# Order of ScalarE's, VectorE's and GpSimd's queues changed in the first window of a two-layer kernel

## The chip, the core and the metric

One core of a Trainium2 chip runs the whole kernel. The metric is the device time of one execution in microseconds (us). The engines are TensorE (PE, matmuls), ScalarE (ACT), VectorE (DVE), GpSimd (POOL) and SyncE (SP), which here only issues DMAs. Each engine works through its own instructions in the order in which the program lists them and waits on semaphores for the others.

## The reference

```python
x = x + _layernorm(_L0_attn_ref(_layernorm(x), qkv_w, out_w, gate_w, norm_w))
x = x + _layernorm(_L0_ffn_ref(_layernorm(x), gate_t, up_t, down_t, gate_s, up_s, down_s))

# _L0_attn_ref: linear attention with a decay, 32 heads of 128, hidden 512
qkv = silu(hidden_states @ qkv_w.T)
scores = einsum('bhnd,bhmd->bhnm', cq, ck) * diag_decay
intra = einsum('bhnm,bhmd->bhnd', scores, cv)
inter = einsum('bhnd,bhde->bhne', cq * q_decay, kv)
kv_next = kv * block_decay + einsum('bhnd,bhne->bhde', ck * k_decay, cv)
attn = intra + inter                         # then RMS norm times norm_w
return sigmoid(hidden_states @ gate_w.T) * normed @ out_w.T

# _L0_ffn_ref: ternary weights, 512 -> 1792 -> 512
hidden = silu(x @ gate_w.T) * (x @ up_w.T)
return hidden @ down_w.T
```

The input is 2 batches of 1024 tokens with 512 values each, in float32.

## The kernel before

Attention is worked off in 32 windows, one for each pair of heads and batch: `window(w)` projects pair w and attends for pair w - 1. After them come 56 steps of the FFN. Every float32 product is made from split operands: a high part rounded to fp32r and a low part, the rest, so that three matmuls stand for one. ScalarE makes the high parts of weights (`split_hi_a`, `split_hi_s`, L867 to L878), GpSimd the low parts (`split_lo_a`, `split_lo_s`, L573 to L586).

A projection of one kind (KK, QQ, VV, GG for k, q, v and the gate) uses seven block products instead of eight, numbered 1 to 7, each of 6 matmuls of 128x512. GpSimd first combines weight blocks into four sums (`combine_weights`, four instructions, L556), VectorE combines blocks of the input (`combine_first`, blocks T_1 to T_4). TensorE makes the products in banks of PSUM, and between them the other engines take partial sums out: ScalarE `keep_s1` after product 1, VectorE `keep_s2` after 6, `keep_s3` after 5, `finish_22`, `finish_12` and `finish_21` after 7, 3 and 4. Product 2 waits for `keep_s1`, 5 for `keep_s2`, 3 for `keep_s3` and 4 for `finish_22` (L2000 to L2032). `activate` applies silu or sigmoid to the four output blocks.

The first window is written out by hand in a function `first_window` for each engine, as the input must be brought in first. Its order on TensorE (L2126 to L2156): transposes of the normalised token tiles 0 to 3 of batch 0 (`first_batch_tile`), two of eight ordinary products (`plain(0)`, `plain(1)`, 12 matmuls each), transposes of tiles 4 to 7, `plain(2)` to `plain(7)`, which give k and q of pair 0, then VV 1, VV 2, two scores, VV 6, 7, 5, 3, 4, two scores, GG 1, 2, 6, 7, 5, 3, 4. Window 1 follows with KK 1, KK 6, contributions, KK 7, KK 2, contributions, KK 5, QQ 1, KK 3, attention, KK 4.

What feeds it: VectorE takes the statistics of a tile (`tile_statistics`, L1373) and the scales (`norm_variances`, `norm_scales`); ScalarE takes the square root and normalises (`normalise`, L827). Of a transposed tile ScalarE writes the high part into `xb` (`plain_hi`, L839), VectorE the low part (`plain_lo`, L1413), and ScalarE keeps a whole copy in `xf` (`keep_plain`, L846). `plain(0)` waits for the four `plain_lo` and for GpSimd's `split_lo_plain(KK)` (L669). Of the combined blocks ScalarE writes the high part (`block_hi`, L856); the low part is VectorE's (`block_lo`, L1441) but for T_1, which is GpSimd's (L663); VV 5 waits for it.

The k of a pair is turned through memory: `turn_k` on VectorE (L1498), a write `k_write` and four reads `k_read` on SyncE (L391 to L402), `k_decay` on ScalarE (L922). The read of half s = 0 waits for the two `k_decay` of half s = 1. The v goes the same way with `v_write`, `v_read` and `turn_v` (L1506), its second read waiting for the first two `turn_v`. `decay_scores` (L1516) multiplies scores with the decay mask. SyncE loads weights one kind after another (L374 to L377), each load waiting until the kind two before has been split.

In windows 1 to 8 there is one more task: the second batch's input is normalised, turned and combined in eight pieces. `load_piece` (L990) has ScalarE issue two DMAs of 256 KB into the tile `piece`, which nothing else uses in the first window; `statistics_of_piece(0, 0)` on VectorE (L1604) waits for them and encloses `turn_v(0, 1, 0)` and `turn_v(0, 1, 1)`.

Of the kernel before, what the change touches and what calls it, by code (L numbers as in the profile page):

```python
# [125 lines left out]
def sandwich_kernel(nc, x, w_attn, w_out, norm_w, tables, w_ints, ffn_scales, down_s, out):  # L126
    ctx = ExitStack()
    with ctx:
# [426 lines left out]
        def _(pool):  # L555
# [25 lines left out]
            def split_lo_s(w, kind):  # L581
                pool.wait_ge(whi_s_done, sums_until(w, kind))
                slot = kind % 2
                pool.tensor_tensor(w_lo[slot][:, S_1:S_4 + 1], ws[:, :, :, :],  # L584
                                   w_hi[slot][:, S_1:S_4 + 1].bitcast(F32),
                                   ALU.subtract).then_inc(wlo_s_done, 1)  # L586
# [91 lines left out]
            def first_window():  # L678
                split_lo_plain(KK)
                split_lo_plain(QQ)  # L680
                combine_weights(0, VV)
                split_lo_a(0, VV)
                split_lo_s(0, VV)
                combine_weights(0, GG)
                split_lo_a(0, GG)
                block_lo(T_1, 4)
                split_lo_s(0, GG)
                pool.wait_ge(block_lo_pool, 1)
                pool.wait_ge(block_lo_dve, 3)
                query_decay(0, 0, 0)  # L690
                query_decay(0, 0, 1)
                combine_weights(1, KK)
                query_decay(0, 1, 0)
                query_decay(0, 1, 1)
                split_lo_a(1, KK)
                split_lo_s(1, KK)
                combine_weights(1, QQ)
                split_lo_s(1, QQ)
                split_lo_a(1, QQ)
# [118 lines left out]
        def _(act):  # L818
# [12 lines left out]
            def y_tile(s):  # L831
                return lambda t: y[:, (s % 2) * CH + t]
# [319 lines left out]

            def first_window():
                square_root(0)
                split_hi_plain(KK)
                normalise(y_tile(0), y_tile(0), 0)
                plain_hi(0)
                split_hi_plain(QQ)
                plain_hi(1)
                plain_hi(2)  # L1160
                square_root(1)
                plain_hi(3)
                for t in range(CH):
                    keep_plain(t)
                normalise(y_tile(1), y_tile(1), 1, range(3))
                plain_silu(0)
                normalise(y_tile(1), y_tile(1), 1, range(3, CH))
                plain_silu(1)
                plain_hi(4)
                plain_hi(5)  # L1170
                keep_plain(4)
                plain_hi(6)
                keep_plain(5)
                plain_hi(7)
                keep_plain(6)
                keep_plain(7)
                plain_silu(2)
                plain_silu(3)
                block_hi(T_2)
                block_hi(T_3)  # L1180
                plain_silu(4)
                block_hi(T_4)
                plain_silu(5)
                split_hi_a(0, VV)
                split_hi_s(0, VV)
                plain_silu(6)
                plain_silu(7)
                split_hi_a(0, GG)
                keep_s1(0, VV)
                block_hi(T_1)  # L1190
                split_hi_s(0, GG)
                activate(0, VV, OUT11)
                k_decay(0, 1, 0)
                k_decay(0, 1, 1)
                k_decay(0, 0, 0)
                k_decay(0, 0, 1)
                activate(0, VV, OUT22)
                activate(0, VV, OUT12)
                split_hi_a(1, KK)
                activate(0, VV, OUT21)  # L1200
                split_hi_s(1, KK)
                keep_s1(0, GG)
                activate(0, GG, OUT11)
                activate(0, GG, OUT22)
                activate(0, GG, OUT12)
                split_hi_a(1, QQ)
                split_hi_s(1, QQ)
                activate(0, GG, OUT21)
                load_piece(0, 0)

            first_window()
            window(1, part=0, next_part=1)
# [156 lines left out]
        def _(dve):  # L1369
# [34 lines left out]
            def y_tile(s):  # L1404
                return lambda t: y[:, (s % 2) * CH + t]
# [319 lines left out]
            def first_window():  # L1725
# [6 lines left out]
                dve.wait_ge(x_in, 16)  # L1732
                for t in range(CH):
                    tile_statistics(y_tile(1), 1, t)
                plain_lo(0)
                norm_variances(1)
                plain_lo(1)
                plain_lo(2)
                norm_scales(1)
                for t in range(3, BT):  # L1740
                    plain_lo(t)
                combine_first(T_1)
                combine_first(T_2)
# [7 lines left out]
                turn_k(0, 0, 0)  # L1751
                turn_k(0, 0, 1)
                keep_s2(0, VV)
                decay_scores(0, 0, 0)
                decay_scores(0, 0, 1)
                keep_s3(0, VV)
                finish_22(0, VV)
                finish_12(0, VV)
                finish_21(0, VV)
                decay_scores(0, 1, 0)  # L1760
                decay_scores(0, 1, 1)
                keep_s2(0, GG)
                turn_v(0, 0, 0)
                turn_v(0, 0, 1)
                keep_s3(0, GG)
                finish_22(0, GG)
                finish_12(0, GG)
                finish_21(0, GG)
                keep_b(0)
# [662 lines left out]
```

## Time and profile before

| what | value |
|---|---|
| median of 3 runs | 2412.8 us (2411.97 to 2414.72) |
| profiled execution | 2410.65 us, span 2408.5 us |
| TensorE busy | 2352.5 us (98%) |
| VectorE busy | 1390.7 us (58%) |
| ScalarE busy | 1207.0 us (50%) |
| GpSimd busy | 1678.1 us (70%) |

Busy times are summed over the span. They say which engine leaves little room, and the timelines say where it waits: each row there is a run of like instructions with its start and duration, and a bracket gives the idle time of the engine just before it and what ended it. The ends of matmuls are modelled, so a time is good to about a tenth of a microsecond.

### The profile page before, as it was taken

Reading aid. Unit: us, or ns where it says so; the run is one execution under the profiler, and the core shown is the slowest. Engines: PE = TensorE matmul, PEld = TensorE weight load, DVE = VectorE, ACT = ScalarE, POOL = GpSimd, SP = SyncE. Lnnn points to the kernel's source line nnn. Section 1 sums busy time; section 2 is a strip of 40 time slices with the busy share of each in tenths; the row PEclk is TensorE's granted clock in tenths of the full one; section 3 lists DMA queues with packets and bytes.
Section 4 is the critical chain, followed back from the end, with each engine's and each line's share of the span. In section 5 each row is a group of like instructions: output and inputs, shape, how many; then the busy total and the mean of one; then the engine's idle time right before and its main releaser. Section 6 shows DMA issues by size and latency. Waiting matters only on the chain.

```text
span 2408.5 us, 38344 instructions
## 1 busy us (share of the span) xinstructions
PE 2352.5 (98%) x12276; PEld 2003.7 (83%) x12276; DVE 1390.7 (58%) x2475; ACT 1207.0 (50%) x1748; POOL 1678.1 (70%) x1322
## 2 busy tenths in 40 slices
PE   6999999999999999989999999999999999899997
PEld 5788888888888888878888888888888888788886
DVE  5555555565666666656565555555555555565655
ACT  5555555555444444435554555444444444366563
POOL 4677777777777777756777777777777776464675
PEclk9999999999999999999999999999999999999999
DMA  3444443444444444464444343443333334512212
GB/s 127 126 136 137 132 131 125 142 142 142 136 138 131 134 142 136 148 209 146 135 136 129 125 132 127 139 140 127 118 112 107 112 109 142 182 54 79 79 62 96
DMA packets 165953, 307.15 MB, mean 128 GB/s; under 512 B 22384, under 2 KB 102256, under 8 KB 163184
## 3 DMA queue, kind: packets, MB, share of 16 engines
q1 hardware_dynamic: 138992, 269.93, 34.6%
q10 hardware_dynamic: 26880, 36.18, 4.6%
q8 instruction: 45, 0.74, 0.1%
q14 instruction: 36, 0.29, 0.0%
HBM read 219.02 MB, written 87.03 MB: 127 GB/s over the span
## 4 chain that ended last, share of the span: by engine, by line
PE 86%; DMA 4%; ACT 3%; DVE 3%; issue 2%; POOL 2%; SPq 0%; DVEq 0%; ACTq 0%; POOLq 0%
PE proj L1995 53%; PE yp L1995 17%; PE sc L2042 4%; PE sc L2065 4%; PE sc L2068 4%; PE sc L2055 3%; DMA k_blocks<-pd 1%; DMA v_tok<-v_blocks 1%; ACT piece L1006 0%; DMA nw<-norm_w 0%; DVE pd L1498 0%; ACT L915 0%; ACT k L915 0%; DMA fs_stage<-ffn_scales 0%; ACT w_even L877 0%
## 5 line engine op out<-in xcount | busy, mean ns | idle before, releaser
L1995 PE MATMUL proj<-xb,w_odd 128*128 128x512 f32 x2694 | 703.4, 399 | 7.1 <-DVE g L1461 3.0
L1995 PE MATMUL proj<-xb,w_even 128*128 128x512 f32 x2694 | 679.4, 396 | 17.2 <-DVE xb L1413 5.0
L1995 PEld LDWEIGHTS proj<-xb,w_even 128*128 128x128 f32 x2694 | 497.5, 189 | 119.5 <-issue 9.7
L1995 PEld LDWEIGHTS proj<-xb,w_odd 128*128 128x128 f32 x2694 | 488.5, 188 | 105.5 <-DVE q L1469 4.8
L599 POOL TENSOR_TENSOR qd<-q,table 128x512 f32<-128x512 f32 x128 | 164.0, 1294 | 194.2 <-ACT q L915 194.2
L1543 DVE TENSOR_TENSOR g<-sc,g 128x512 f32<-128x512 f32 x128 | 88.4, 691 | 298.1 <-ACT sq L929 298.0
L590 POOL TENSOR_TENSOR ow_lo<-v_tok,ow_hi 128x1024 fp32r<-128x1024 f32 x32 | 76.6, 2394 | 235.7 <-ACT ow_hi L883 235.7
L1550 DVE TENSOR_TENSOR y<-yp,y 128x512 f32<-128x512 f32 x240 | 164.2, 684 | 121.1 <-PE yp L1995 120.2
L1995 PE MATMUL proj<-x_t,f_hi 128*128 128x512 f32 x896 | 214.2, 392 | 2.5 <-issue 2.5
L1995 PE MATMUL yp<-ow_hi,g_hi 128*128 128x512 f32 x512 | 202.5, 396 | 1.3 <-DVE y L1550 1.3
L584 POOL TENSOR_TENSOR w_odd<-ws,w_odd 128x1024 fp32r<-128x1024 f32 x63 | 151.2, 2400 | 72.4 <-ACT w_odd L877 72.4
L1995 PEld LDWEIGHTS proj<-x_t,f_hi 128*128 128x128 f32 x896 | 169.2, 189 | 38.0 <-issue 2.7
L1995 PE MATMUL yp<-ow_hi,g_lo 128*128 128x512 f32 x512 | 199.5, 390 | 0.0
L1995 PE MATMUL yp<-ow_lo,g_hi 128*128 128x512 f32 x512 | 199.5, 390 | 0.0
L2065 PE MATMUL sc<-pd,v 128*128 128x128 f32 x1024 | 187.0, 274 | 1.2 <-DVE state L1535 1.2
L2068 PE MATMUL sc<-qd,state 128*128 128x128 f32 x896 | 173.4, 275 | 0.0
L2065 PEld LDWEIGHTS sc<-pd,v 128*128 128x128 f32 x1024 | 159.4, 191 | 11.5 <-issue 1.6
L615 POOL TENSOR_TENSOR g_lo<-g,g_hi 128x512 fp32r<-128x512 f32 x128 | 163.3, 1295 | 7.9 <-ACT g_hi L934 7.9
L611 POOL TENSOR_TENSOR sumsq<-sumsq,sq 128x512 f32<-128x512 f32 x124 | 160.5, 1294 | 4.7
L720 POOL TENSOR_TENSOR h_lo<-hid,h_hi 128x512 fp32r<-128x512 f32 x56 | 73.3, 1310 | 113.5 <-ACT h_hi L1266 113.5
L922 ACT ACTIVATE kd<-k_tok,table 128x512 f32<-128x512 f32 x128 | 85.6, 716 | 132.7 <-DMA k_tok<-k_blocks 132.7
L584 POOL TENSOR_TENSOR w_even<-ws,w_even 128x1024 fp32r<-128x1024 f32 x63 | 152.0, 2413 | 0.0
(193 smaller groups left out, 4418.6 us busy)
## 6 DMA issues: line engine op xcount, KB each, us to landing
raw<-w_attn SPq DMA_DIRECT2D x128, 512.0 KB, 3.6
k_blocks<-pd SPq DMA_DIRECT2D x64, 512.0 KB, 3.5
k_tok<-k_blocks SPq DMA_DIRECT2D x256, 128.0 KB, 2.8
v_blocks<-vf SPq DMA_DIRECT2D x64, 512.0 KB, 2.7
v_tok<-v_blocks SPq DMA_DIRECT2D x256, 128.0 KB, 2.8
v_tok<-w_out SPq DMA_DIRECT2D x32, 512.0 KB, 4.4
fraw<-w_ints SPq DMA_DIRECT2D x13, 1024.0 KB, 4.9
piece<-w_ints ACTq DMA_DIRECT2D x21, 512.0 KB, 4.3
```

The costliest lines, as they stand in the source:

```text
L584: pool.tensor_tensor(w_lo[slot][:, S_1:S_4 + 1], ws[:, :, :, :], w_hi[slot][:, S_1:S_4 + 1].bitcast(F32), ALU.subtract).then_inc(wlo_s_don ...
L590: pool.tensor_tensor(ow_lo[:, :, :], ow, ow_hi[:, :, :].bitcast(F32), ALU.subtract).then_inc(owlo_done, 1)
L599: pool.tensor_tensor(qd[:, s, h].rearrange("p (c n) -> p c n", c=CH), q[:, h, half(s)].rearrange("p (c n) -> p c n", c=CH), decay.unsqueez ...
L611: pool.tensor_tensor(total, total, sq[:, h], ALU.add).then_inc(ss_done, 1)
L615: pool.tensor_tensor(g_lo[:, h], g[:, h, half(s)], g_hi[:, h].bitcast(F32), ALU.subtract).then_inc(glo_done, 1)
L922: act.activation(kd[:, s, h].rearrange("p c (i d) -> p i c d", i=QUADS), k_tok[:, :, h], ACT.Copy, scale=table[:, TAB_K + h:TAB_K + h + 1] ...
L1543: dve.tensor_tensor(at, sc[h][:, :], at, ALU.mult).then_inc(gated_done, 1)
L1550: dve.tensor_tensor(y[:, t], yp[t % 2][:, :], y[:, t], ALU.add).then_inc(yacc_done, 1)
L1995: last = pe.matmul(psum, s, m, start=start and n == 0, stop=n == len(terms) - 1, skip_group_check=more)
L2042: last = pe.matmul(sc[h][:, chunk(c)], k[:, h, tok], q[:, h, tok], start=True, stop=True)
L2065: last = pe.matmul(sc[h][:, chunk(c)], v[:, s, c, h], pd[:, s, h, c], start=True, stop=not inter)
L2068: last = pe.matmul(sc[h][:, chunk(c)], state[:, h, (c - 1) % CH], qd[:, s, h, chunk(c)], start=False, stop=True)
```

## The change

The same instructions run on the same engines; only their order within three queues differs, and with it their place relative to waits. All of it is in `first_window`. ScalarE: the first normalisation goes ahead of the split of KK, the four `plain_hi` stand together ahead of the split of QQ, `square_root(1)` between the `keep_plain`; later `load_piece(0, 0)` moves from the end to behind `block_hi(T_1)`, `activate(0, VV, OUT11)` ahead of `split_hi_s(0, GG)`, and `keep_s1(0, GG)` ahead of the splits of the next KK. VectorE: the first four `plain_lo` stand together ahead of `norm_variances(1)`; `keep_s3` and `finish_22` of VV go ahead of `decay_scores`, those of GG ahead of `turn_v`. GpSimd: `block_lo(T_1, 4)` goes ahead of the combination and the first split of GG.

```diff
@@ gpsimd, first_window
                 split_lo_s(0, VV)
+                block_lo(T_1, 4)
                 combine_weights(0, GG)
                 split_lo_a(0, GG)
-                block_lo(T_1, 4)
                 split_lo_s(0, GG)
@@ scalar, first_window
                 square_root(0)
+                normalise(y_tile(0), y_tile(0), 0)
                 split_hi_plain(KK)
-                normalise(y_tile(0), y_tile(0), 0)
-                plain_hi(0)
+                for t in range(CH):
+                    plain_hi(t)
                 split_hi_plain(QQ)
-                plain_hi(1)
-                plain_hi(2)
+                keep_plain(0)
+                keep_plain(1)
                 square_root(1)
-                plain_hi(3)
-                for t in range(CH):
-                    keep_plain(t)
+                keep_plain(2)
+                keep_plain(3)
                 normalise(y_tile(1), y_tile(1), 1, range(3))
...
                 block_hi(T_1)
+                load_piece(0, 0)
+                activate(0, VV, OUT11)
                 split_hi_s(0, GG)
-                activate(0, VV, OUT11)
                 k_decay(0, 1, 0)
                 k_decay(0, 1, 1)
                 k_decay(0, 0, 0)
                 k_decay(0, 0, 1)
                 activate(0, VV, OUT22)
                 activate(0, VV, OUT12)
+                activate(0, VV, OUT21)
+                keep_s1(0, GG)
                 split_hi_a(1, KK)
-                activate(0, VV, OUT21)
                 split_hi_s(1, KK)
-                keep_s1(0, GG)
                 activate(0, GG, OUT11)
...
                 activate(0, GG, OUT21)
-                load_piece(0, 0)
@@ vector, first_window
                     tile_statistics(y_tile(1), 1, t)
-                plain_lo(0)
+                for t in range(CH):
+                    plain_lo(t)
                 norm_variances(1)
-                plain_lo(1)
-                plain_lo(2)
                 norm_scales(1)
-                for t in range(3, BT):
+                for t in range(CH, BT):
                     plain_lo(t)
...
                 keep_s2(0, VV)
+                keep_s3(0, VV)
+                finish_22(0, VV)
                 decay_scores(0, 0, 0)
                 decay_scores(0, 0, 1)
-                keep_s3(0, VV)
-                finish_22(0, VV)
                 finish_12(0, VV)
...
                 keep_s2(0, GG)
+                keep_s3(0, GG)
+                finish_22(0, GG)
                 turn_v(0, 0, 0)
                 turn_v(0, 0, 1)
-                keep_s3(0, GG)
-                finish_22(0, GG)
                 finish_12(0, GG)
```

## Rows read from the trace of the kernel before

**Rows 1.** The page's busy time, share of the span and instructions of each engine.

```profile
PE 2352.5 (98%) x12276; PEld 2003.7 (83%) x12276; DVE 1390.7 (58%) x2475; ACT 1207.0 (50%) x1748; POOL 1678.1 (70%) x1322
```

**Rows 2.** Timeline of TensorE: start us, duration us, engine, line, operation, tiles, count [idle before].

```profile
10.79 1.94 PE L2103 MATMUL sc<-ident,y 128*128 128x128 f32 x8 [10.79 <-ACT y L827]
12.52 1.91 PE L2103 MATMUL yp<-ident,y 128*128 128x128 f32 x8
19.43 7.17 PE L1995 MATMUL proj<-xb,w_even 128*128 128x512 f32 x24 [4.99 <-DVE xb L1413]
...
54.17 1.67 PE L1995 MATMUL proj<-xb,w_even 128*128 128x512 f32 x6 [1.24 <-POOL xb L663]
56.63 3.01 PE L1995 MATMUL proj<-xb,w_even 128*128 128x512 f32 x12 [0.78 <-DVE vf L1461]
...
64.06 5.78 PE L1995 MATMUL proj<-xb,w_odd 128*128 128x512 f32 x24 [1.26 <-ACT g L899]
71.89 3.01 PE L1995 MATMUL proj<-xb,w_odd 128*128 128x512 f32 x12 [2.06 <-DVE g L1461]
...
83.78 1.66 PE L1995 MATMUL proj<-xb,w_even 128*128 128x512 f32 x6 [1.63 <-DVE k L1455]
...
87.07 1.66 PE L1995 MATMUL proj<-xb,w_even 128*128 128x512 f32 x6 [0.28 <-DVE k L1461]
...
90.05 1.64 PE L1995 MATMUL proj<-xb,w_even 128*128 128x512 f32 x6
```

**Rows 3.** Timeline of ScalarE over the same stretch.

```profile
8.88 1.06 ACT L1145 ACTIVATE w_even<-raw 128x1024 fp32r<-128x1024 f32 x1 [0.87 <-DMA raw<-w_attn]
9.85 2.92 ACT L827 ACTIVATE y<-y,shift,rstd 128x512 f32<-128x512 f32 x4
...
46.60 1.05 ACT L856 ACTIVATE xb<-tt 128x1024 fp32r<-128x1024 f32 x1
50.01 1.06 ACT L877 ACTIVATE w_odd<-ws 128x1024 fp32r<-128x1024 f32 x1 [2.35 <-POOL ws L570]
...
58.95 1.34 ACT L922 ACTIVATE kd<-k_tok,table 128x512 f32<-128x512 f32 x2 [4.28 <-DMA k_tok<-k_blocks]
...
61.23 0.83 ACT L871 ACTIVATE w_even<-raw 128x768 fp32r<-128x768 f32 x1
```

**Rows 4.** Timeline of VectorE over the same stretch.

```profile
8.26 0.16 DVE L1401 SCALAR_TENSOR_TENSOR shift<-meanvar,rstd 128x4 f32<-128x4 f32 x1
11.51 2.47 DVE L1373 BATCH_NORM_STATS2 stats<-y 128x6 f32<-128x512 f32 x4 [3.09 <-DMA y<-x]
...
14.89 1.74 DVE L1384 TENSOR_SCALAR var_eps<-meanvar 128x4 f32<-128x4 f32 x1
...
18.60 0.68 DVE L1413 TENSOR_TENSOR xb<-yp,xb 128x512 fp32r<-128x512 f32 x1
...
71.19 0.65 DVE L1461 TENSOR_TENSOR g<-proj,g 128x512 f32<-128x512 f32 x1
...
79.90 1.29 DVE L1608 BATCH_NORM_STATS2 tile_stats<-piece 128x6 f32<-128x512 f32 x2 [4.19 <-DMA piece<-x]
...
87.57 0.88 DVE L1448 TENSOR_SCALAR v_tok<-v_tok,nw 128x512 f32<-128x512 f32 x2 [0.56 <-DMA nw<-norm_w]
```

**Rows 5.** Timeline of GpSimd over the same stretch.

```profile
14.27 2.34 POOL L669 TENSOR_TENSOR w_odd<-raw,w_odd 128x1024 fp32r<-128x1024 f32 x1 [1.88 <-ACT w_odd L1145]
...
47.05 0.74 POOL L562 TENSOR_TENSOR ws<-raw 128x256 f32<-128x256 f32 x1
...
51.75 2.37 POOL L663 TENSOR_TENSOR xb<-tt,xb 128x1024 fp32r<-128x1024 f32 x1
...
79.21 1.84 POOL L577 TENSOR_TENSOR w_odd<-raw,w_odd 128x768 fp32r<-128x768 f32 x1
```

**Rows 6.** Timeline of SyncE's DMA queue.

```profile
54.75 1.73 SPq L401 DMA_DIRECT2D k_tok<-k_blocks  x4
```

**Rows 7.** The chain of work that ended last, in order of time: start us, us, what.

```profile
43.98 5.08 DMA k_blocks<-pd
...
100.28 3.60 DMA k_blocks<-pd
```

## The prediction, made before the result was known

> **What bounds the kernel now.** Start with the busy line of the page: TensorE is busy for 98% of the span [rows 1]. So the question is only where it waits. Every line of the diff lies in one of the four `first_window` functions, so I read TensorE's timeline up to 90 us [rows 2] and look at the bracket behind each row, which is the wait and what ended it. Six waits there can be moved by an order of queues: 4.99 us at 19.43 (VectorE's `xb`), 1.24 at 54.17 (GpSimd's `xb`), 1.26 at 64.06 (ScalarE's `g`), 2.06 at 71.89 (VectorE's `g`), 1.63 at 83.78 and 0.28 at 87.07 (VectorE's `k`). They sum to 11.5 us. A wait can't always go to nothing: behind product 5 the next one needs `keep_s3` of what product 5 just wrote, and 54.17 to 56.63 shows what that costs with a free VectorE (0.78 us). Then I read the queues of ScalarE, VectorE, GpSimd and SyncE over the same stretch and place each instruction anew. Times below are us from the span's start; "shift" is how much earlier TensorE is than before.
>
> **Term 1, the opening (shift 2.90).** ScalarE holds the normalisation of tiles 0 to 3 behind a weight split that waits for its DMA until 8.88, though VectorE has the scales ready at 8.42 (8.26 + 0.16) [rows 3, 4]. In the new order normalising starts at 8.45 and takes 2.92, to 11.4; the split (1.06) follows, to 12.4; then four `plain_hi` at some 0.48 apart (they overlap by a tenth), to 14.3. TensorE's 16 transposes start 0.94 after the first normalisation, as they do now (9.85 to 10.79), so at 9.4, and take 3.64 (10.79 to 14.43), to 13.05: none of the `plain_hi` waits for them. VectorE doesn't move ahead: the statistics of tiles 4 to 7 wait for their DMA and run 11.51 to 13.98 [rows 4]. But behind them the four `plain_lo` now stand together, 0.60 apart (0.68 each, overlapping): 13.9 to 16.4, instead of ending at 19.28 (18.60 + 0.68). GpSimd's split of the first weights takes the same 2.3 to 2.4 us as the one of row 14.27 [rows 5], 12.4 to 14.8, in time. So the first product starts at 16.5 instead of 19.43.
> What could be late next is ScalarE's second normalisation. `square_root(1)` waits for VectorE's `var_eps`, and that instruction took 1.74 us before: it started at 14.89 and ended at 16.63, just as GpSimd's split of 14.27 did (14.27 + 2.34 = 16.61) [rows 4, 5]. In the new order it starts at 16.7 under the split of QQ (15.25 to 17.6) and again ends with it. After it come square root, two `keep_plain`, three normalisations (2.2), a table load of 1.28, `plain_silu(0)` and the fourth normalisation: ScalarE is free at 23.6, and `plain_silu(1)` can start at 23.75. 0.15 us is left; what is missed there moves the queue of ScalarE, with the splits of VV in it, and not TensorE at once.
> The Trainium skill, in "SBUF — State Buffer", section "SBUF: two separate sides", says of this that VectorE and GpSimd hold a common port pair as an exclusive lock for a whole instruction. The trace agrees, with 1.74 us for 4 elements; by a mere sharing of bandwidth ScalarE would have 0.85 us to spare instead of 0.15, so the rule makes the smaller gain likelier.
>
> **Term 2, `block_lo(T_1)` (shift 1.24 more).** It ended at 54.12 behind combination and split of GG [rows 5]. Its input `block_hi(T_1)` ends at 47.66 [rows 3], now 44.76. GpSimd is free by then, so it runs 44.8 to 47.2. TensorE wants it at 52.93 - 2.90 = 50.03. The wait goes, the 0.78 us behind it stays (with `decay_scores` behind `keep_s3`, the score turn's DMA can't lengthen it).
>
> **Term 3, GG product 2 (shift 0.18 less).** What is moved back pays here. `combine_weights(0, GG)` now starts at 47.2 and takes 2.93 (four instructions as that of 47.05, to 49.98): 50.1, as late as before. ScalarE's `split_hi_s(0, GG)` waits for it, 50.1 to 51.15 (before 50.01 to 51.07), and the two `k_decay` of the second half stand behind it; their data land at 50.4, so they run 51.1 to 52.4. SyncE's next `k_read` waits for them: it goes out at 52.5 instead of 54.75 [rows 6], and so the last two `k_decay` start at 58.95 - 2.25 = 56.7 [rows 3]. From there to GG 2 it was 5.11 us (58.95 to 64.06), among it two weight splits of KK, 0.83 and 1.06 [rows 3] less their overlaps of 0.1, that `keep_s1(0, GG)` now passes: 3.4 us. GG 2 starts at 60.1, TensorE is there at 62.80 - 4.14 = 58.66. The wait is 1.44 instead of 1.26. Those splits end at 61.2 and GpSimd's at 66.4, TensorE wants them from 69.3.
>
> **Term 4, GG product 3 (shift 1.31 more).** `keep_s3(0, GG)` stood behind `turn_v`, which waited for a DMA, and began at 71.19. Now it starts when product 5 is done, 65.85, and takes 0.65 [rows 4]. With the handovers TensorE waits 0.75 instead of 2.06. The turns slip behind `finish_22`, to 67.1 to 68.4; the second read of v, which waits for them, goes out at 68.45, and with the 4.2 us that the same form of read took for k (54.75 to 58.95) [rows 3, 6] its data are there at 72.6.
>
> **Term 5, `load_piece(0, 0)` (shift 1.63 and 0.28 more).** VectorE waited for the piece until 79.90, and `turn_v`, `keep_s2(1, KK)` and the state updates stood behind [rows 4]. Issued at about 43.3 it has long landed. VectorE is then bound by the v data at 72.6: two turns, small steps, `keep_s2(1, KK)` at 75.2. TensorE wants it at 83.78 - 1.63 - 5.27 = 76.9. The wait goes, and with it the 0.28 us for `keep_s3`, as the state updates are done earlier.
>
> **The sum.** 2.90 + 1.24 - 0.18 + 1.31 + 1.63 + 0.28 = 7.18 us. Of the 56 us in which TensorE is idle (2408.5 - 2352.5) the rows above hold 23; what follows is a queue that TensorE bounds, so the shift is carried to the end. One check is the output weights. SyncE loads them behind `weights(1, GG)`, which waits for GpSimd's split until 81.05 (79.21 + 1.84) [rows 5]; this split is bound by the last GG product and comes only 5.4 earlier, 75.6. The weights' data reach VectorE at 87.57 [rows 4] less some 6.8 = 80.8, and `finish_22(1, KK)` is through by 82.2; TensorE wants it at 90.05 - 7.2 = 82.85 [rows 2]. It holds, by 0.6. The profiled execution took 2410.65 us (span 2408.5), so it would become 2403.5; the median of the runs shown, 2412.8, is 2.15 above, so the predicted median is **2405.6**.
>
> **Costs that the trace doesn't show.** (a) The piece's 512 KB now travel beside the turn of k. A `k_blocks` write took 5.08 us beside another 512 KB and 3.60 later [rows 7]: 1.5 us is the price of such company, for each of two legs. The first 0.65 us are hidden behind ScalarE's split (term 3). Bounds: 0 to 2.4 us; I take 0, because the writes are nearly through when the piece's data begin to move. (b) TensorE's clock in the opening. The first 24 matmuls took 7.17 us against 5.78 for 24 later ones: the first seven or so ran at the 1.2 GHz level, 0.43 us apart, the rest at 2.4 GHz, 0.23 apart, after the engine had idled for 5.0 us [rows 2]. With an idle time of 3.5 us, it may rise at once (1.4 us more gain, of which ScalarE lets some 1.1 through) or as much later (1.4 less). I take no change. By the Trainium skill, "TensorE: Matmul & The Clock Gate", Part 1, the array begins at half clock after idling and the moment at which it rises varies between runs; the trace agrees on the half clock, and by the page the sum stays 7.2 with a spread of about 0.5 us.
>
> **The rivals.** A: the piece's load delays the turn of k by its full price, 2.4 us at GG 2: gain 4.8, 2408.0. For it: those legs decide GG 2. Against: the timing above. 0.12. B: the opening yields less, since the clock rises later or the 0.15 us of ScalarE is missed and the rest of the slack too: gain 5.5, 2407.3. 0.15. C: given back in window 1: the output weights land 1.5 us later, at 82.3; then `finish_22(1, KK)` comes 0.9 us late and the transposes of the piece, which had only about a quarter of a us to spare, 1.3: gain 5.9, 2406.9. 0.12. D: the reorder doesn't do what it says in the opening, since VectorE or the QQ split holds the fourth `plain_lo` where it is: only terms 2 to 5, gain 4.3, 2408.5. 0.05. E, slower: the shorter idle time leaves the clock low for the whole run of products from 16.5 to 43. Each 128x512 matmul then costs 0.20 more; from 7.18 / 0.20 = 36 more slow ones on it ends on the other side. The stretch has some 114, so up to 2421. Against it: before, seven were slow after a longer idle time. 0.02. F: more gain, the clock up at once: 8.3, 2404.5. 0.06.
>
> **Numbers.** The forecast itself (gain 6.4 to 8) has 0.48; rivals A to F have 0.52. A measurement of this kernel can tell about 0.2%, 4.8 us, from no change. The forecast, B, C, F and half of A are above: 0.87. The other half of A, D: 0.11. Slower: 0.02. The range goes from 2403.4 (F with a run at the low edge of those shown) to 2409.0 (just past A and D).
>
> **What would show it.** TensorE's timeline: first product at 16.5; no wait ended by GpSimd's `xb`; GG 2 at 60.1 after 1.4 us ended by ScalarE's `g`; GG 3 after 0.75; KK 5 of window 1 near 76.9 without a wait; the products of window 1 some 7.2 us earlier. A wait at GG 2 of over 2 us means A; a first row of 24 matmuls much over 7.2 us, or the second normalisation after 19, means B; a wait ended by `k` from `finish_22` or by the piece means C. The prediction is wrong if the shift at 110 us isn't that of the end.

## The result, and the profile after

| what | before | after |
|---|---|---|
| median of 20 runs each | 2412.44 us (2407.37 to 2415.62) | 2406.3 us (2403.98 to 2411.25) |
| ratio | | 0.9977, 95% interval 0.9971 to 0.9983 |
| profiled execution | 2410.65 us, span 2408.5 | 2405.24 us, span 2403.2 |

By the ratio the change is faster by 0.23%, about 5.5 us (4.1 to 7.0 by its interval; the two medians are 6.1 apart). The forecast was a gain of 7.2 and a time of 2405.6, with a range of 2403.4 to 2409.0: the sign and the time hold, and about a quarter of the gain is missing. The page of the profile after, which answers to [rows 1]:

```profile
PE 2355.4 (98%) x12276; PEld 2005.5 (83%) x12276; DVE 1383.0 (58%) x2475; ACT 1208.9 (50%) x1748; POOL 1679.1 (70%) x1322
```

TensorE is busy for 2.9 us more than before, with the same instructions. That is the first hint that a removed wait isn't the whole account. In the profile lines from here on, rows between those shown are left out. TensorE's timeline of the changed kernel, columns as in [rows 2]:

```profile
9.32 1.94 PE L2102 MATMUL sc<-ident,y 128*128 128x128 f32 x8 [9.32 <-ACT y L827]
16.21 7.94 PE L1994 MATMUL proj<-xb,w_even 128*128 128x512 f32 x24 [3.25 <-DVE xb L1413]
44.28 1.65 PE L1994 MATMUL proj<-xb,w_even 128*128 128x512 f32 x6 [0.69 <-ACT vf L899]
47.48 4.34 PE L1994 MATMUL proj<-xb,w_even 128*128 128x512 f32 x18
52.60 3.04 PE L1994 MATMUL proj<-xb,w_even 128*128 128x512 f32 x12 [0.78 <-DVE vf L1461]
60.55 7.39 PE L1994 MATMUL proj<-xb,w_odd 128*128 128x512 f32 x24 [1.75 <-ACT g L899]
68.73 3.06 PE L1994 MATMUL proj<-xb,w_odd 128*128 128x512 f32 x12 [0.79 <-DVE g L1461]
78.78 1.62 PE L1994 MATMUL proj<-xb,w_even 128*128 128x512 f32 x6
82.02 1.66 PE L1994 MATMUL proj<-xb,w_even 128*128 128x512 f32 x6 [0.26 <-DVE k L1461]
105.40 2.88 PE L1994 MATMUL proj<-xb,w_even 128*128 128x512 f32 x12
```

Read it against [rows 2] as the shift, how much earlier each row starts. The first product: 3.22 us. The products at 52.60: 4.03, and no wait ends with GpSimd's `xb` any more. GG 2 at 60.55: 3.51. GG 3 at 68.73: 3.16. KK 5 of window 1 at 78.78: 5.00. The last row is the pair of products VV 6 and 7 of window 1: 4.56. The row at 44.28 is VV 2. Before, these two were:

```profile
46.76 1.65 PE L1995 MATMUL proj<-xb,w_even 128*128 128x512 f32 x6 [0.69 <-ACT vf L899]
109.96 2.20 PE L1995 MATMUL proj<-xb,w_even 128*128 128x512 f32 x9
```

The span is 5.3 shorter. That it is close to 4.56 says little: from this pair to the end a trace takes 2298.5 us before, 2297.8 after, and 2301.8 in a second trace of the changed kernel (run 1 below).

Two rows hold more than a wait. At 16.21, 24 products take 7.94 us, not 7.17; and at 60.55, behind a wait of 1.75 us, 24 products take 7.39 us where before they took 5.78. For the second the view by windows of the changed kernel shows why (stretch, length; busy time and count of PE, PEld, DVE, ACT and POOL; granted clock; DMA share; GB/s):

```profile
60.50:62.00 1.50, 1.45 (x6) 1.21 (x7) 0.00 (x0) 1.50 (x2) 1.50 (x2) 0.96 1.02 410
62.00:64.00 2.00, 2.00 (x6) 1.52 (x6) 0.00 (x0) 1.97 (x3) 2.00 (x2) 0.50 0.51 188
64.00:66.00 2.00, 2.00 (x8) 1.57 (x7) 0.69 (x1) 0.09 (x1) 2.00 (x2) 0.67 0.02 6
66.00:68.00 2.00, 1.94 (x9) 1.25 (x7) 0.02 (x1) 0.00 (x0) 1.86 (x3) 1.00 0.64 197
```

From 62 to about 65 the granted clock is 0.50, the 1.2 GHz level, with TensorE busy throughout. It makes these products 7.39 - 5.78 = 1.6 us longer, in this trace. For the first row the same view prints a granted clock of 1.00, though the products are slow (some 8 in 3 us, where 24 take 5.7 later on). So it does in the trace before: the 1.2 GHz level which the prediction gives its first seven is read from the distance of the products alone, and the granted clock doesn't show it. The first line is of the changed kernel, the second of the one before:

```profile
17.00:20.00 3.00, 3.00 (x8) 2.32 (x8) 0.93 (x3) 2.38 (x5) 2.34 (x4) 1.00 0.58 188
20.00:23.00 3.00, 3.00 (x9) 2.36 (x8) 0.00 (x0) 2.98 (x4) 0.00 (x0) 1.00 0.00 0
```

VectorE's timeline of the changed kernel, `var_eps` of the opening and then from 67 us on, answers to [rows 4]:

```profile
16.39 1.20 DVE L1384 TENSOR_SCALAR var_eps<-meanvar 128x4 f32<-128x4 f32 x1
67.98 0.69 DVE L1461 TENSOR_TENSOR g<-proj,g 128x512 f32<-128x512 f32 x1 [2.30 <-PE proj L1994]
69.55 1.30 DVE L1506 STREAM_TRANSPOSE v<-v_tok 128x512 f32<-128x512 f32 x2
72.50 1.28 DVE L1608 BATCH_NORM_STATS2 tile_stats<-piece 128x6 f32<-128x512 f32 x2
76.09 0.71 DVE L1506 STREAM_TRANSPOSE v<-v_tok 128x512 f32<-128x512 f32 x1 [2.31 <-DMA v_tok<-v_blocks]
77.99 0.68 DVE L1455 TENSOR_TENSOR k<-proj,k 128x512 f32<-128x512 f32 x1
83.30 0.88 DVE L1448 TENSOR_SCALAR v_tok<-v_tok,nw 128x512 f32<-128x512 f32 x2 [1.34 <-DMA nw<-norm_w]
```

`keep_s3(0, GG)` (67.98) no longer stands behind the turns, and the piece (72.50) is awaited no longer. But VectorE still waits for a DMA: the second half of v comes at 76.09, where the forecast had 72.6. `keep_s2(1, KK)`, which TensorE awaits for KK 5, stands behind it at 77.99. No wait shows at 78.78, since TensorE was late itself, by the low clock (run 1 bears this out).

### The profile page after: what moved, and what is told of

The parts are those of the page before. It is cut to its first block, busy times and chain, and to the rows that moved or that the text cites. A ratio compares the mean times of both kernels' runs of the same rounds, so it can differ in the third digit from the quotient of the medians.

```text
span 2403.2 us, 38344 instructions
## 1 busy us (share of the span) xinstructions
PE 2355.4 (98%) x12276; PEld 2005.5 (83%) x12276; DVE 1383.0 (58%) x2475; ACT 1208.9 (50%) x1748; POOL 1679.1 (70%) x1322
## 4 chain that ended last, share of the span: by engine, by line
PE 86%; ACT 3%; DMA 3%; issue 3%; DVE 3%; POOL 1%; SPq 0%; DVEq 0%; ACTq 0%; POOLq 0%
PE proj L1994 53%; PE yp L1994 18%; PE sc L2041 4%; PE sc L2064 4%; PE sc L2067 4%; PE sc L2054 3%; DMA k_blocks<-pd 1%; DVE pd L1498 1%; ACT piece L1006 0%; ACT k L915 0%; DMA v_tok<-v_blocks 0%; ACT L915 0%; DMA v_blocks<-vf 0%; DMA fs_stage<-ffn_scales 0%; ACT sq L929 0%
```

## The experiments

Each ratio is to the kernel before, with 95% interval. Where a few tenths of a us decide, I use the trace: S is the time from VV 2 (after the opening) to the pair VV 6 and 7 of window 1, so it leaves the opening out. Before it is 109.96 - 46.76 = 63.20; after 105.40 - 44.28 = 61.12, with the 1.6 us of low clock in it. Each S is of a single trace. Before and run 2, which have the same order from VV 2 on, differ by 0.9, and the two traces of the changed kernel by 0.2: a difference of less than 0.9 us between two S shows nothing by itself. Behind the pair the thirteen traces take 2295.7 to 2301.8 us to the end, so a profiled span can't confirm a difference in S; only the medians could, and most of their intervals overlap.

**1. The changed kernel once more**, with no edit, to see whether the low clock belongs to it.

> The changed kernel once more, for a second trace. In its first one two things cost what the forecast didn't have: the first 24 products took 7.94 us instead of 7.17, and the granted clock fell to 0.5 from about 62 to 65 us, behind a wait of 1.75 us at GG product 2, so that GG 2, 6, 7 and 5 took 7.39 us instead of 5.78. Theory 1 (the low clock is brought on by this wait and the ones before it) expects the same place and some 7.4 us again, and GG 3 near 68.7. Theory 2 (the clock falls by chance, wherever it is) expects full clock there in this trace, 5.8 us, GG 3 near 67.1, and a low stretch perhaps elsewhere. Ratio to before by both 0.997 to 0.9985.

Measured: 2406.51 us, ratio 0.9983 (0.9974 to 0.9992), span 2406.5. TensorE's timeline of this run:

```profile
43.79 1.65 PE L1994 MATMUL proj<-xb,w_even 128*128 128x512 f32 x6 [0.69 <-ACT vf L899]
60.03 5.73 PE L1994 MATMUL proj<-xb,w_odd 128*128 128x512 f32 x24 [1.70 <-ACT g L899]
78.20 1.67 PE L1994 MATMUL proj<-xb,w_even 128*128 128x512 f32 x6 [1.32 <-DVE k L1455]
104.72 2.88 PE L1994 MATMUL proj<-xb,w_even 128*128 128x512 f32 x12
```

Nearly the same wait of 1.70 us, and no low clock behind it. Now KK 5 waits 1.32 us and KK 3 0.24: most of what the low clock took in the first trace, the wait at KK 5 takes in this one, and S is 60.93, 0.2 less than with the low clock. So the low clock is no fixed part of the change and cost little by the pair of VV, and the term that is missing is the fifth: of its 1.91 us, 0.35 were had at that place (1.63 + 0.28 before, 1.32 + 0.24 here).

**2 and 3. Only the opening, and only the rest.** Run 2 has the opening's reorder alone (ScalarE up to the first normalisation of tiles 4 to 7 and VectorE's `plain_lo`), run 3 everything else. The core of run 2 against the changed kernel (it undoes `block_lo`, the order of ScalarE from `block_hi(T_1)` on, and VectorE's from `keep_s2(0, VV)` on), and that of run 3:

```diff
 block_hi(T_1)
-load_piece(0, 0)
-activate(0, VV, OUT11)
 split_hi_s(0, GG)
+activate(0, VV, OUT11)
...
```

```diff
 square_root(0)
-normalise(y_tile(0), y_tile(0), 0)
 split_hi_plain(KK)
-for t in range(CH):
-    plain_hi(t)
+normalise(y_tile(0), y_tile(0), 0)
+plain_hi(0)
 split_hi_plain(QQ)
...
```

> Of the change only the opening (ScalarE up to the fourth keep_plain, VectorE up to norm_scales(1)). All theories: first product at 16.2 to 16.5, against 19.43 before. If the longer low clock of the first 24 products belongs to the earlier start, they take about 7.9 us and the shift from there to 60 us is 2.2 to 2.5 us; if it was chance they take 7.2 and the shift is 2.9 to 3.2. Without the other parts the waits of 1.24, 1.26, 2.06, 1.63 and 0.28 us stand as before. Gain at the end 2.2 to 3 us, ratio about 0.999.

> The changed kernel with the opening of before: GpSimd's block_lo, ScalarE's later moves, VectorE's keep_s3 and finish_22. By the sum of the prediction it gains 7.18 - 2.90 = 4.3 us at 110 us; by the first trace of the changed kernel, where the shift was 2.47 after the opening and 4.56 at 105 us, only 2.1. The difference is the low clock behind GG product 2: theory 1 expects it here too (GG 2 to 5 in 7.4 us, gain about 2.1 to 2.6), theory 2 expects 5.8 us and a gain of 3.5 to 4.

Measured: opening only 2408.07 us, 0.999 (0.9981 to 0.9999), first product at 16.28, S = 62.31. Rest only 2407.67 us, 0.9994 (0.9985 to 1.0003), S = 60.81. By the ratios the halves give 2.4 and 1.4 us, each interval some 2 us wide on either side, so the times don't divide the gain well; the traces do. The opening brings the first product 19.43 - 16.28 = 3.15 us forward, and the rest shortens S by 63.20 - 60.81 = 2.39 us. The opening alone shortens S by 0.9 too, though it touches nothing there: its KK 5 waits 0.96 instead of 1.63, and 0.2 isn't placed. This is the measure of how much S varies. Run 3's 24 first products took 8.08 us with the old opening, where before took 7.17: their pace varies with the same order.

**4. A shorter wait at GG 2.** GG 2 waits for the last `k_decay`. Here the first pair of `k_decay` goes ahead of GG's split and `keep_s1(0, GG)` ahead of two outputs of VV.

```diff
 activate(0, VV, OUT11)
-split_hi_s(0, GG)
 k_decay(0, 1, 0)
 k_decay(0, 1, 1)
+split_hi_s(0, GG)
...
 activate(0, VV, OUT22)
+keep_s1(0, GG)
 activate(0, VV, OUT12)
 activate(0, VV, OUT21)
-keep_s1(0, GG)
```

> The changed kernel, with the first two k_decay ahead of split_hi_s(0, GG) and keep_s1(0, GG) ahead of the silus OUT12 and OUT21 of VV. The wait at GG 2 goes from 1.75 us to about 0.7. Theory 1: the clock doesn't fall, GG 2 to 5 take 5.8 us, GG 3 starts at 66.1 instead of 68.7, 2.6 us gained there; at KK 5 a wait of about 1.8 us comes back, since the v data are no earlier (turns at 76.1) and keep_s2(1, KK) stands behind them, so that 0.5 to 1 us is left at 105 us. Theory 2: the wait's 1.05 us is gained at GG 2, nothing else, and is lost again at KK 5 for the same reason: the same time as the changed kernel in a run without the low stretch.

Measured: 2405.56 us, 0.998 (0.9971 to 0.9989). The wait at GG 2 is 0.69, a us less, but TensorE's timeline has this further on:

```profile
74.38 1.65 PE L1994 MATMUL proj<-xb,w_even 128*128 128x512 f32 x6 [1.30 <-ACT k L899]
78.22 1.66 PE L1994 MATMUL proj<-xb,w_even 128*128 128x512 f32 x6 [1.30 <-DVE k L1455]
```

S is 61.20, no shorter than the 60.93 of run 1. In this trace the us gained at GG 2 is given back in full: a new wait arises at KK 2, on ScalarE's `k`, and KK 5 waits as before for VectorE, which waits 3.52 us for the first half of v and 2.56 for the second. Behind GG 2 the v turn decides.

**5. `load_piece(0, 0)` back at the end of ScalarE's order.**

```diff
 block_hi(T_1)
-load_piece(0, 0)
 activate(0, VV, OUT11)
...
 activate(0, GG, OUT21)
+load_piece(0, 0)
```

> The changed kernel with load_piece(0, 0) at the end of ScalarE's first window again. In the second trace of the changed kernel KK 5 of window 1 still waited 1.32 us, now for the v data (turn_v at 75.23), not for the piece. Theory V (the v turn is the bound behind the moved piece): the piece, issued at 71 to 72, lands 4.2 later, the turns and keep_s2(1, KK) follow, and KK 5's wait grows from 1.3 to 2.5 to 3 us; the move was worth 1.2 to 1.7 us at 105 us. Forecast of the prediction: 1.91 us. Theory P (the piece's 512 KB slow the k turn): without them the two k_blocks writes land earlier than 5.1 and 4.5 us after their issue, and the wait at GG 2 falls from 1.70 to under 1.3 us.

Measured: 2406.4 us, 0.999 (0.9981 to 0.9999). TensorE's timeline, then VectorE's:

```profile
79.59 1.65 PE L1994 MATMUL proj<-xb,w_even 128*128 128x512 f32 x6 [3.36 <-DVE k L1455]
```

```profile
75.55 1.29 DVE L1608 BATCH_NORM_STATS2 tile_stats<-piece 128x6 f32<-128x512 f32 x2 [4.60 <-DMA piece<-x]
```

GG 2 waits 1.72 us without the piece's traffic, and 1.70 with it: rival A, by which the piece delays the turn of k, falls. KK 5 waits 3.36 us, 2.0 more than in run 1, some of which is won back later; S is 62.42, 1.5 more. So moving the piece is worth 1.5 us in S by these two traces, beside the other parts of the change.

**6. The two writes of v apart.** In the changed kernel `activate(0, VV, OUT12)` and `OUT21` are adjacent, and with them the two writes to `v_blocks` that SyncE issues. Here OUT21 goes two steps later.

```diff
 activate(0, VV, OUT12)
-activate(0, VV, OUT21)
 keep_s1(0, GG)
 split_hi_a(1, KK)
+activate(0, VV, OUT21)
 split_hi_s(1, KK)
```

> The changed kernel with ScalarE's activate(0, VV, OUT21) behind keep_s1(0, GG) and split_hi_a(1, KK). In both traces of the changed kernel the two v_blocks writes went out 0.5 us apart and the second took 5.3 us to land; before they were 1.3 us apart and it took 2.66. Theory W (the silus moved together send both writes at once, and they hold each other up): the second write goes out 1.3 us later, takes some 3 to 4 us instead of 5.3, so the first turn_v comes at 68 to 69 instead of 69.05 and KK 5's wait shrinks by up to 1 us. Rival (the writes are slow for another reason, such as the piece or the weight loads): the second still takes 5.3 us, all of the v turn comes 1.3 us later and KK 5 waits 2.6. In both cases GG 2 waits 0.5 us less, 1.2 instead of 1.70.

Measured: 2406.59 us, 0.9985 (0.9976 to 0.9994), S = 61.07. The chain of work, in order of time, has the second write in most kernels (start, us). The opening only (run 2, where this part is as before), run 1 and run 6:

```profile
60.42 2.65 DMA v_blocks<-vf
```

```profile
59.52 5.32 DMA v_blocks<-vf
```

```profile
61.72 3.78 DMA v_blocks<-vf
```

The write is shorter by 1.5 us, but, counted from VV 2, it goes out 1.25 later (61.72 - 44.74 against 59.52 - 43.79), so it lands only 0.3 earlier; KK 5 again waits 1.31, and the 0.5 us that GG 2 waits less (1.22) are gone. Pulling the writes apart gains nothing. Nor is their distance what makes the second one long: in run 7 the two go out just as close, 0.52 us apart, and the second lands 3.83 us after its issue. Run 1 first, then run 7: SyncE's queue with the two writes and with the first read of v, which goes out as soon as the second write has landed.

```profile
59.00 0.84 SPq L407 DMA_DIRECT2D v_blocks<-vf  x2
64.86 1.74 SPq L417 DMA_DIRECT2D v_tok<-v_blocks  x4
```

```profile
58.87 0.84 SPq L407 DMA_DIRECT2D v_blocks<-vf  x2
63.23 1.76 SPq L417 DMA_DIRECT2D v_tok<-v_blocks  x4
```

What differs is one packet of another queue. The view of DMA packets lists, besides the queue of the kernel's own DMAs (q1), queues of the kind "instruction" (q8, q14). Run 1 from 62.5 to 63.0 us and from 63.4 to 65.2 (packets, MB, share of 16 engines):

```profile
q8 instruction: 1, 0.02, 11.7%
q1 hardware_dynamic: 3, 0.01, 2.5%
```

and run 7 from 62.5 to 63.5:

```profile
q8 instruction: 1, 0.02, 5.8%
q1 hardware_dynamic: 1, 0.00, 0.0%
```

The q8 packet is 16 KB and takes 0.94 us (11.7% of 16 engines in 0.5 us). In run 1 it starts at 62.74, when three packets of the write are still to come; they start only at 63.66, when it is through, and the write counts as landed at 64.84. In run 7 it starts at 62.74 as well, directly behind the write's last packet, and the write lands at 63.22. The other traces agree. In the six with 5.3 to 5.4 us (the two of the changed kernel, runs 3, 5, 9 and 10) it starts before the write's last packets; before and in run 2, with 2.65 us, after them; in run 4 (4.83 us) just behind the issue of the write, and in run 6 itself (3.78 us) within it. From the issue of the first write, the second landed after 3.91 us before (1.26 apart), 4.35 in run 7 (0.52 apart) and 5.80 to 5.91 in the six. So the small distance costs 0.4 us at most, and this packet in the way some 1.5. That the packet holds up one of the 16 engines is the reading that fits these times; no run moves it on purpose.

**7. `block_lo(T_1, 4)` back behind GG's split**, which undoes terms 2 and 3.

```diff
 split_lo_s(0, VV)
-block_lo(T_1, 4)
 combine_weights(0, GG)
 split_lo_a(0, GG)
+block_lo(T_1, 4)
```

> The changed kernel with GpSimd's block_lo(T_1, 4) behind combine_weights and split_lo_a of GG again. VV 5 waits 1.2 us again and its start costs another 0.3. The combination runs 2.3 us earlier, so split_hi_s(0, GG) no longer holds the first k_decay: k_read goes out at the landing of the second k write, and GG 2 waits 0.3 to 0.7 instead of 1.70. If both are so, the move was worth only 0.1 to 0.5 us up to GG 2 instead of the 1.24 - 0.18 = 1.06 of the prediction; if it was worth 1.06, GG 2 still waits 1.4 or more.

Measured: 2403.89 us, 0.9977 (0.9967 to 0.9986). TensorE's timeline:

```profile
50.94 1.66 PE L1994 MATMUL proj<-xb,w_even 128*128 128x512 f32 x6 [1.86 <-POOL xb L663]
60.23 5.73 PE L1994 MATMUL proj<-xb,w_odd 128*128 128x512 f32 x24 [0.69 <-ACT g L899]
```

From VV 2 (42.90) to GG 2 it is 17.33 us, and 16.24 in run 1 (60.03 - 43.79): the move is worth 1.09 us there, where terms 2 and 3 had 1.24 - 0.18 = 1.06. But S is 60.24, 0.7 *shorter* than in run 1. With TensorE a us later at GG 2 and v read at 63.23 instead of 64.86, KK 5 doesn't wait at all. 0.7 us is less than S varies, and the earlier read is the packet of run 6, which here just missed the write. So this run shows no gain by putting `block_lo` back. It does fit with run 1, where TensorE waited 1.32 us at KK 5: a us lost at GG 2 would have cost nothing there.

**8. Four further moves together**: as in run 4 the first `k_decay` ahead of the split; `keep_s1(0, GG)` and `split_hi_a(1, KK)` ahead of OUT21; `finish_12(0, GG)` ahead of the first turns of v; `keep_s2(1, KK)` ahead of the last two. The last, on VectorE:

```diff
-            def statistics_of_piece(j, n):
+            def statistics_of_piece(j, n, between=None):
...
-                turn_v(n, 1, 0)
+                if between is None:
+                    turn_v(n, 1, 0)
                 for s in range(HALVES):
                     dve.bn_aggr(tile_meanvar[:, s], tile_stats[:, s]).then_inc(piece_step, 1)
+                if between is not None:
+                    between()
+                    turn_v(n, 1, 0)
...
-                keep_s2(w, KK)
+                if not (first and rms_of is None):
+                    keep_s2(w, KK)
...
-            statistics_of_piece(0, 0)
+            statistics_of_piece(0, 0, between=lambda: keep_s2(1, KK))
```

> The changed kernel and more: the first k_decay ahead of split_hi_s(0, GG), keep_s1(0, GG) and split_hi_a(1, KK) ahead of OUT21 of VV, VectorE's finish_12(0, GG) ahead of turn_v, keep_s2(1, KK) ahead of the last two turn_v. If the v turn is what holds KK 5 and not the number of waits in all, the wait at KK 5 goes to 0 to 0.3 us, that at GG 2 to 0.7, and TensorE is 2 to 2.8 us ahead of the changed kernel at 105 us without low clock in between: ratio to before about 0.9970. Rival: the output weights, loaded behind weights(1, GG), hold KK 4 or the piece instead and give 1 us or more back.

Measured: 2402.61 us, the lowest median of all, 0.9974 (0.9964 to 0.9984), S = 59.72, the shortest. VectorE's timeline:

```profile
72.26 0.69 DVE L1455 TENSOR_TENSOR k<-proj,k 128x512 f32<-128x512 f32 x1 [0.71 <-ACT k L899]
73.84 1.30 DVE L1506 STREAM_TRANSPOSE v<-v_tok 128x512 f32<-128x512 f32 x2 [0.88 <-DMA v_tok<-v_blocks]
```

KK 5 doesn't wait; KK 3 does, for 0.61, the transposes of the piece for 0.21 and QQ 4 for 0.61. The ratio's interval overlaps that of the changed kernel, so the runs don't show that this version beats it; only the traces put it ahead, by 60.93 - 59.72 = 1.2 us, a little more than S varies.

**9. The turns of v ahead of `keep_s3(0, GG)`**, as before; the rest as changed. This undoes term 4.

```diff
 keep_s2(0, GG)
-keep_s3(0, GG)
-finish_22(0, GG)
 turn_v(0, 0, 0)
 turn_v(0, 0, 1)
+keep_s3(0, GG)
+finish_22(0, GG)
```

> The changed kernel with VectorE's keep_s3(0, GG) and finish_22(0, GG) behind the first two turn_v again (term 4 undone). If the terms simply add, GG 3 waits some 2.1 us instead of 0.79, and 1.3 us is lost at 105 us. If the v turn is the bound behind it, as the second trace of the changed kernel says (first v data at 69.05, 2.6 us after GG 5 is done), GG 3 waits for both turns, 4.5 to 5 us, KK 5 then waits 0, and the net loss at 105 us is 2.5 to 3.5 us.

Measured: 2410.74 us, 1.0004 (0.9995 to 1.0013). Two steps in one queue, put back, undo the whole gain. TensorE's timeline, VectorE's and the chain of work:

```profile
61.16 5.73 PE L1994 MATMUL proj<-xb,w_odd 128*128 128x512 f32 x24 [1.75 <-ACT g L899]
72.19 5.04 PE L1994 MATMUL proj<-xb,w_odd 128*128 128x512 f32 x12 [5.29 <-DVE g L1461]
110.92 2.88 PE L1994 MATMUL proj<-xb,w_even 128*128 128x512 f32 x12
```

```profile
70.25 1.30 DVE L1506 STREAM_TRANSPOSE v<-v_tok 128x512 f32<-128x512 f32 x2 [5.35 <-DMA v_tok<-v_blocks]
```

```profile
60.65 5.39 DMA v_blocks<-vf
```

GG 3 waits 5.29 us instead of the 2.06 of before: TensorE comes earlier, and the v data, with their write of 5.39 us, don't. Behind that idle time the granted clock stood at 0.50 from 70 to 75 and 12 products took 5.04 us, not 3.04. The pair of VV starts at 110.92, a us later than before (109.96), and S is 66.01, 5.1 us more than in run 1; 2.5 to 3.5 was expected, and the low clock wasn't.

**10. `keep_s2(1, KK)` alone ahead of the last turns of v**, the diff of run 8 without the rest.

> The changed kernel with one thing more: VectorE's keep_s2(1, KK) ahead of the last two turn_v, which wait for the second v read. Theory V: KK 5's wait goes from 1.32 us to 0 to 0.1, the turns themselves are no later than before (the data decide), TensorE is 1.0 to 1.6 us ahead of the second trace of the changed kernel at 105 us. Rival: KK 5 is held by something else behind it as well (the state updates, the output weights), and the wait turns up at KK 3 or KK 4 with more than half of its length.

Measured: 2404.61 us, 0.9977 (0.9968 to 0.9986). TensorE's timeline:

```profile
59.27 7.35 PE L1999 MATMUL proj<-xb,w_odd 128*128 128x512 f32 x24 [1.77 <-ACT g L899]
81.22 1.67 PE L1999 MATMUL proj<-xb,w_even 128*128 128x512 f32 x6 [0.79 <-DVE k L1461]
```

The low clock again (7.35 us). KK 5 is free, and KK 3 behind it takes over 0.79 of the 1.32, more than half: the rival of the expectation. The state updates still stand behind the v data, which landed at 75.49, and the turns followed at 75.51. A TensorE that came 1.6 us earlier would have waited there for the same data, so the low clock can't be taken off S, which is 62.04, 1.1 more than in run 1. The trace shows the wait moved and not a gain.

**11. Run 8 with `block_lo(T_1, 4)` back**, as in run 7.

> The fastest variant so far with GpSimd's block_lo(T_1, 4) behind the combination and split of GG again. With the old place VV 5 waits 1.2 to 1.9 us, GG 2 only 0.69 instead of 1.00, and up to GG 2 some 1 us is lost. If this were all, the stretch from VV 2 to the pair VV 6 and 7 of window 1 would take 60.5 to 60.9 us instead of 59.7. If the second v_blocks write again lands faster with the old place (3.9 us against 5.3 in the changed kernel), nothing of it is gained here, since keep_s2(1, KK) no longer stands behind the turns.

Measured: 2404.54 us, 0.9975 (0.9966 to 0.9985), S = 60.69 and 59.72 without the edit. With the queue behind GG 2 in order, moving `block_lo` is worth 1.0 us in S by these two traces (up to GG 2 1.23: 60.86 - 44.12 against 58.63 - 43.12); in the changed kernel (run 7) nothing of it was left. The times of runs 8 and 11 can't be told apart.

## Why the prediction was right, and where it was off

**Term 1, the opening, 2.90: right.** The first product came 3.22 us earlier; the input of this trace landed 0.30 earlier (11.21 against 11.51), which leaves 2.92. `var_eps` ran as foreseen under GpSimd's split of QQ (15.20 to 17.57): 1.20 us from 16.39, to 17.59. The Trainium skill ("SBUF — State Buffer", "SBUF: two separate sides") has GpSimd and VectorE exclude each other on a shared port pair; the trace agrees, with 1.20 us for 4 elements a row, ending with the split. The bound for the clock held too, and no more can be said of it: over the eleven traces of the new and the two of the old opening, the first 24 products took 7.0 to 8.5 us, 7.17 and 8.08 of them with the old one; the means are 7.64 and 7.63. The first trace has B's sign, a row of 7.94 us, but not its other one: the second normalisation began at 18.69. With two traces of the old order, the spread explains the row, and an effect of the order of some tenths isn't excluded.

**Term 2, `block_lo(T_1)`, 1.24: right, a little low.** The shift was 2.48 at VV 2 (46.76 against 44.28) and 4.03 at the products of 52.60, 1.55 more. The wait itself is 1.24. The other 0.3 is that a wait parts a row of matmuls: 18 products without a break take 4.34 us (47.48 in the trace after), the 12 and 6 of before, parted by the wait, 2.98 + 1.67 = 4.65.

**Term 3, GG 2, -0.18: off by 0.3.** The wait was 1.75, 1.70 in run 1, and 1.44 was forecast: `combine_weights`, the split and the last `k_read` each came 0.1 to 0.4 later than placed (SyncE's read at 52.94, forecast 52.5). With term 2, run 7 has 1.09 for 1.06, but that the sum fits is luck: with the block put back in the changed kernel VV 5 waits 1.86 us, not 1.24, and GG 2 waits 0.69, which is 1.0 less and not 0.18. Rival A's extra 2.4 us were not there, with or without the piece (run 5).

**Term 4, GG 3, 1.31: right in its size (0.79 us of wait, forecast 0.75), wrong as a term by itself.** The prediction took what the wait had been before. Run 9 shows what the wait would be in the changed kernel: 5.29 us, plus 2.0 for the clock behind it. Without this move there is no gain at all (0.9995 to 1.0013).

**Term 5, the piece, 1.91: this is the step that failed.** "Their data are there at 72.6" was too early. That time came from a first turn at 67.1, placed by VectorE's queue alone, and from the duration of a read of k. VectorE's timeline of run 1:

```profile
69.05 1.30 DVE L1506 STREAM_TRANSPOSE v<-v_tok 128x512 f32<-128x512 f32 x2 [1.76 <-DMA v_tok<-v_blocks]
75.23 0.71 DVE L1506 STREAM_TRANSPOSE v<-v_tok 128x512 f32<-128x512 f32 x1 [2.44 <-DMA v_tok<-v_blocks]
77.46 0.68 DVE L1455 TENSOR_TENSOR k<-proj,k 128x512 f32<-128x512 f32 x1
```

The first turns waited for their data and ran at 69.05, so the second read went out at 70.42 and not at 68.45, 2.0 later; it took 4.8 us instead of 4.2 (in the first trace 70.93 to 76.09). Together that is the 2.6 us between 72.6 and 75.23. KK 5, wanted at 76.9, needs `keep_s2(1, KK)`, which starts 2.2 us behind the data: 1.32 us of wait, and 0.24 more at KK 3. TensorE was at KK 5 when forecast, at 76.88 (78.20 - 1.32). The prediction put at nothing what the write of v costs beyond its old duration. In run 1 the second write took 5.32 us where it had taken 2.66, and the read waits for it. Counted from the issue of the first write that is 1.9 us more; 0.4 of it is there too when the writes are merely close (run 7), and 1.5 goes with the packet of the queue q8 that falls among the write's last packets (run 6). In run 7, where it missed them, KK 5 didn't wait.

**The sum.** In run 1, with no low clock behind GG 2, the shift was 2.97 at VV 2 (forecast 2.90), 4.03 at GG 2 (3.96), 5.35 at GG 3 (71.89 - 66.54; forecast 5.27) and 5.57 at KK 3 (87.07 - 81.50; forecast 7.18). So up to GG 3 the sum held within 0.1, and 1.7 of the 1.94 that is missing at the pair of VV (5.24) belongs to term 5. The last 0.33 goes behind KK 3, 0.22 of it by the transposes of the piece (94.46 - 89.11 = 5.35), of which rival C said that they had only a quarter of a us to spare; the rest of C, a wait for the output weights, didn't come, though `nw` was in use at 83.30, only 4.3 earlier than before. In the trace after, 4.56 is left, with 1.6 of low clock. The cases of rivals D, E and F didn't occur. That the time fell into the range is in part luck and width: a gain of 5.5 is outside the forecast's own 6.4 to 8 and is the number of rival B, by a mechanism that no rival had. The prediction's last sign, the same shift at 110 us as at the end, doesn't hold in run 1 (5.24 there, 2.0 at the end); behind that place the traces differ by up to 6.1 us whatever the order, so one trace can't decide it.

**What stays open.** What sets the time of the q8 packet. It starts 3.4 to 3.9 us after the first write's issue in those six traces, 3.87 in run 7, and 3.8 before and in run 2: a tenth of a us decides whether it meets the write. Whether the change makes this likelier isn't shown; with the writes 0.52 apart it was 6 of 8 traces. Open too is what brings the low clock behind the wait at GG 2. It came in 2 of the 6 traces with a wait of 1.68 to 1.77 there (the first one and run 10) and in none of the 7 with a shorter one; with so few, that can be chance.

## What to carry to other kernels

When consecutive waits on the bounding engine are taken away, don't add them up: each one hides how late the next input is, and the second chain here (product, write, read and turn of v) took back 1.7 us of the 7.2, so place that chain anew first, with its DMAs. When a DMA takes longer than before, look at what else the queues carried at its end before you blame the step that was moved. And where a term of a us or two is at stake, take a second trace: a clock stretch of 1.6 us can cover a wait of 1.3.

## What the runs showed of the hardware

- Two DMAs of 512 KB, 0.52 us apart on SyncE's queue: the second landed 5.3 to 5.4 us after its issue in six traces, 4.8 in run 4 and 3.8 in run 7; 1.26 us apart it took 2.65 in two traces, and 1.7 to 3.2 us apart 3.3 to 3.8 in three.
- A packet of 16 KB of a queue of the kind "instruction" took 0.93 us at the least, and 1.46 at the most (run 4). Where it started before the last packets of such a write, these came only behind it, and the write landed 1.5 us later than in run 7, where it started directly behind them.
- TensorE's pace: a wait costs some 0.3 us beyond its idle time. Rows of 6, 12, 18 and 24 products took 1.62, 2.98, 4.34 and 5.73 us: each six more add 1.36 to 1.39, and some 0.26 comes once for each row.
- The first 24 products behind the opening's idle time took 7.0 to 8.5 us from trace to trace, old order or new.
- Idle times of 1.70 and 1.75 us in the same kernel were followed by 24 products in 5.73 and in 7.39 us: the granted clock stayed at 1 once and fell to 0.50 once.
